# A fused transformer layer on eight cores: work moved at the seam between two attentions

## The chip, the cores and the metric

The kernel runs on the 8 cores of one Trainium2 chip. Each core computes 8 of the 64 sequences; the weights are repeated and no core talks to another. The metric is the device time in microseconds of the slowest core, the median of several runs. Engines are named as in the profile: PE is TensorE, DVE is VectorE, ACT is ScalarE, POOL is GpSimd, SP is SyncE, which here only issues DMA.

## What is computed

```python
h = tok(x)                       # image patches, 16 tokens of 256
h = concatenate([h, txt], axis=1)           # 16 + 128 = 144 tokens
h = h + attn(layernorm(h))       # attention 1: 16 heads of 16, plus residual
y = layernorm(h)
h = h + ffn(y)                   # attention 2, then experts
# ffn: x = y + attention(rmsnorm(y)); out = x + moe(rmsnorm(x))
#   attention: q = [q_nope | rope(q_rope)], k = [kv | rope(k_rope)], causal mask,
#              softmax(q k^T / 8) v, output projection Wo
#   moe: shared expert + top 2 of 8 experts, silu(x Wg) * (x Wu) Wd
```

The change touches the end of attention 1 (its last three sequences) and the start of attention 2 (its first two).

## The kernel before

Every engine has one hand-written program, and the order in which calls stand in it is the order in which that engine works. Semaphores order the engines among each other: `need(engine, sem, value)` and `wait_ge` hold an engine's whole queue. So a call that waits holds everything written behind it on its engine.

Attention 1 (the part `A`) loops over sequences s = 0 to 7, with n = s + 1 being scored while s is weighed. There are four groups of heads g = 0 to 3. For each, on PE: `scores_t(s, g)` and `scores_t_rem` (keys by queries, with the maxima of the rows already in), `scores(n, g)` and `scores_rem` (queries by keys of the next sequence, only for its maxima). DVE takes `maxima(n, g)` of these, `split_max(n, half)` cuts them into two bf16 parts, PE turns them (`turn_max`, L389), ACT copies them (`max_rows`), DVE spreads them (`spread_max`, L519). ACT's `exps(s, g)` follow each `scores_t`. `weigh(s, pair)` (L433, L436) multiplies the exponentials by the values, `out_even` (ACT) and `out_odd` (DVE) fetch the result into `ou` and `den`, `sums` shuffles the sums, `inv_sums` (ACT, L598 and L600) inverts them, `divide` (POOL, L645) makes `a_ot`. `fc(s - 1)` (L450) is the output projection, one sequence behind, and `residual(s - 1)` (DVE, L548) adds it to `h`.

Attention 2 (the part `B`) is prepared for its sequence 0 inside the last sequences of attention 1. `project_rope` (L884, 20 matmuls) and `project_nope` (L867, 16 matmuls) multiply the normed input `xr`; `rope_raw` (ACT, L1151 and L1152) copies the first into `b_raw`. The rotation is `turn` (DVE, a shuffle of `b_raw`, L1057), `times_cos` (L1225), `times_sin` (L1063) and `rotate` (L1069), the last three on POOL for sequence 0, while `times_sin` and `rotate` are on DVE for the others. `rope_short` and `rope_high` (ACT), `rope_low` and `keys_low` (POOL) split the rotated result. `nope_high` (ACT, L1142 and L1145) and `nope_low` (DVE, L1049) split the other part. SP then copies the four pieces into `b_stacks` by 16 DMAs in the order qnh, rhi, qnl, rlo (L804), each four waiting for its piece. `cast` (ACT, L1170) makes bf16 of them when all 16 have landed, and `B.scores` (L910, L913) needs the cast.

In the loop of attention 2, PE starts with `project_rope(n)`, then `scores(s, 0)`, `project_nope(n)`, scores 1 to 3 with `scores_rem`; DVE with `turn(n)`, `times_sin(n)`, `maxima`, `rotate(n)` and so on. Before sequence 0's maxima of attention 2 are turned (L938), DVE must be through all five `maxima` of it.

PSUM banks tie the two: `project_rope(1)` writes banks 4 and 5, which `weigh(7, 0)` used, and `B.scores_rem` writes bank 2, which `weigh(7, 1)` used.

## Time and profile before

| | us |
|---|---|
| median of 3 runs | 414.12 (413.34 to 414.48) |
| the profiled execution | 413.95 |
| its span on core 2, the slowest core | 412.1 |
| spans of cores 0 to 7 | 410.1, 411.2, 412.1, 408.9, 411.7, 409.1, 411.2, 409.1 |

Busy shares of core 2's span: PE 87%, DVE 59%, ACT 55%, POOL 40%. The chain that ended last lies 41% on PE, 16% on nothing that the profile shows ("issue"), 15% on DVE, 8% on POOL.

TensorE's granted clock from 140 to 150 us of each core's span, mean: core 0 0.66, core 1 0.78, core 2 0.66, core 3 0.66, core 4 0.72, core 5 0.66, core 6 0.73, core 7 0.66. From 60 to 140 us it is 1.00 on all of them, and from 160 to 400 us too.

Where things stand in core 2's time: attention 1 scores its last sequence (7) from 128 us, weighs it from 141.75 to 153, attention 2's first scores stand at 155.89, its first turned maxima at 165.23. The timelines give the start of an instruction or a run of them, its length, the engine, the line, what is written from what, and in brackets the idle time in front with what ended it.

### The profile page before, as it was taken

Reading aid. Unit: us, or ns where it says so; the run is one execution under the profiler, and the core shown is the slowest. Engines: PE = TensorE matmul, PEld = TensorE weight load, DVE = VectorE, ACT = ScalarE, POOL = GpSimd, SP = SyncE. Lnnn points to the kernel's source line nnn. Section 1 sums busy time; section 2 is a strip of 40 time slices with the busy share of each in tenths; the row PEclk is TensorE's granted clock in tenths of the full one; section 3 lists DMA queues with packets and bytes.
Section 4 is the critical chain, followed back from the end, with each engine's and each line's share of the span. In section 5 each row is a group of like instructions: output and inputs, shape, how many; then the busy total and the mean of one; then the engine's idle time right before and its main releaser. Section 6 shows DMA issues by size and latency. Waiting matters only on the chain.

```text
span 412.1 us, 9938 instructions; the slowest of 8 cores (408.9 to 412.1 us)
## 1 busy us (share of the span) xinstructions
PE 359.8 (87%) x3776; PEld 310.0 (75%) x3776; DVE 244.7 (59%) x679; ACT 225.6 (55%) x513; POOL 164.3 (40%) x193
## 2 busy tenths in 40 slices
PE   5577588889888778999799999989799989999996
PEld 4465466677666566788687878777579989998996
DVE  5162679888986927384847566654662543544433
ACT  1144266677665636668586777675555353343331
POOL 2165445564442435061716151424313732433331
PEclk9996599999999879999999999999999999999999
DMA  7967887434560131345242423313000000100101
GB/s 157 278 152 176 139 219 144 125 97 101 116 146 0 30 88 36 82 129 144 67 133 61 134 71 86 87 29 95 24 2 2 2 0 2 38 2 0 40 1 39
DMA packets 22527, 33.73 MB, mean 82 GB/s; under 512 B 5916, under 2 KB 14012, under 8 KB 22480
## 3 DMA queue, kind: packets, MB, share of 16 engines
q1 hardware_dynamic: 20896, 31.84, 30.8%
q0 software_dynamic: 864, 0.85, 2.0%
q8 instruction: 30, 0.49, 0.5%
q10 hardware_dynamic: 720, 0.41, 0.5%
q14 instruction: 17, 0.14, 0.1%
HBM read 18.54 MB, written 5.90 MB: 59 GB/s over the span
## 4 chain that ended last, share of the span: by engine, by line
PE 41%; issue 16%; DVE 15%; POOL 8%; ACT 7%; DMA 6%; SPq 6%; POOLq 0%; DVEq 0%; ACTq 0%
PE psum L1443 10%; PE psum L1468 5%; DMA a_spill<-a_part 4%; PE psum L1006 3%; SPq L804 3%; DMA h<-in_txt 2%; DVE b_nmax L1079 2%; PE psum L947 2%; PE psum L953 2%; PE psum L948 2%; PE psum L949 2%; PE psum L450 1%; DVE m_up L1486 1%; SPq L250 1%; PE psum L884 1%
## 5 line engine op out<-in xcount | busy, mean ns | idle before, releaser
L1443 PE MATMUL psum<-m_xn,m_up 128*128 128x384 f32 x324 | 61.5, 339 | 0.0
L1443 PEld LDWEIGHTS psum<-m_xn,m_up 128*128 128x128 f32 x324 | 56.3, 188 | 0.9 <-issue 0.6
L1639 POOL TENSOR_TENSOR m_hidden<-m_hidden,m_hidden 128x384 fp32r<-128x384 f32 x26 | 26.9, 1035 | 56.0 <-ACT m_hidden L1618 56.0
L1618 ACT ACTIVATE m_hidden<-m_hidden 128x384 fp32r<-128x384 f32 x26 | 13.7, 526 | 46.8 <-DVE m_hidden L1554 41.0
L1225 POOL TENSOR_TENSOR b_with_cos<-b_raw,b_rope_cos 128x720 f32<-128x720 f32 x8 | 13.7, 1718 | 63.2 <-ACT b_raw L1152 63.2
L1551 DVE TENSOR_TENSOR m_gated<-psum,m_silu 128x384 f32<-128x384 f32 x23 | 12.8, 558 | 40.2 <-PE psum L1443 25.8
L1468 PE MATMUL psum<-m_hidden,m_down 128*128 128x384 f32 x156 | 31.2, 336 | 0.0
L592 ACT ACTIVATE a_prob<-psum 128x576 f32<-128x576 f32 x32 | 20.8, 650 | 14.6 <-PE psum L420 14.2
L330 PE MATMUL psum<-a_xn,a_wqk 128*128 128x144 f32 x128 | 22.9, 336 | 5.5 <-DVE a_xn L465 3.2
L1468 PEld LDWEIGHTS psum<-m_hidden,m_down 128*128 128x128 f32 x156 | 27.5, 188 | 0.0
L495 DVE TENSOR_REDUCE a_nmax<-psum 128x4 f32<-128x576 f32 x32 | 24.1, 754 | 3.7 <-PE psum L377 3.1
L1186 ACT ACTIVATE b_prob<-psum 128x512 f32<-128x512 f32 x32 | 19.0, 594 | 13.3 <-PE psum L953 13.3
L1242 POOL TENSOR_TENSOR b_ot<-b_ouz,b_rz 128x576 f32<-128x576 f32 x8 | 14.8, 1845 | 27.2 <-ACT b_rz L1203 27.2
L330 PEld LDWEIGHTS psum<-a_xn,a_wqk 128*128 128x128 f32 x128 | 20.1, 225 | 7.1 <-issue 4.6
L1079 DVE TENSOR_REDUCE b_nmax<-psum 128x4 f32<-128x512 f32 x32 | 21.2, 681 | 2.8 <-PE psum L913 2.8
L1170 ACT ACTIVATE b_stack_b<-b_stacks 128x512 bf16<-128x512 f32 x32 | 18.2, 624 | 4.1 <-DMA b_stacks<-b_roped_lo 4.1
L1102 DVE COPY b_ouz<-psum 128x512 f32<-128x512 f32 x16 | 10.9, 684 | 15.1 <-PE psum L980 15.1
L867 PE MATMUL psum<-b_xr,b_wq_nope 128*128 128x144 f32 x128 | 17.7, 291 | 2.2 <-ACT b_raw L1152 1.4
L633 POOL TENSOR_TENSOR a_rest<-a_qk,a_part 128x288 f32<-128x288 f32 x16 | 12.0, 750 | 18.4 <-ACT a_part L572 18.1
L1006 PE MATMUL psum<-b_ot,b_wo 128*128 128x144 f32 x128 | 17.7, 292 | 1.1 <-POOL b_ot L1242 1.1
L948 PE MATMUL psum<-b_stacks,b_roped_hi 128*128 128x512 f32 x32 | 18.6, 582 | 0.0
L1611 ACT ACTIVATE m_silu<-psum 128x384 f32<-128x384 f32 x27 | 13.2, 488 | 9.9 <-PE psum L1443 9.8
(249 smaller groups left out, 1008.8 us busy)
## 6 DMA issues: line engine op xcount, KB each, us to landing
a_stacks<-a_spill SPq DMA_DIRECT2D x48, 144.0 KB, 3.8
a_spill<-a_part SPq DMA_DIRECT2D x32, 144.0 KB, 2.7
b_stacks<-b_nope SPq DMA_DIRECT2D x64, 72.0 KB, 2.0
b_stacks<-b_roped_hi SPq DMA_DIRECT2D x32, 72.0 KB, 2.0
b_stacks<-b_roped_lo SPq DMA_DIRECT2D x32, 72.0 KB, 2.0
m_raw_up<-in_up SPq DMA_DIRECT2D x4, 512.0 KB, 4.3
m_raw_down<-in_down SPq DMA_DIRECT2D x4, 256.0 KB, 4.3
h<-in_txt SPq DMA_DIRECT2D x2, 448.0 KB, 7.4
```

The costliest lines, as they stand in the source:

```text
L330: mm = pe.matmul(ps[:, qk_bank(n, which), t * T:(t + 1) * T], wqk[:, k, 2 * which + t, :], xn[n % STAGES][:, k, :], start=(k == 0), stop=( ...
L495: dve.tensor_reduce(nmax[:, 0, HPG * g:HPG * g + HPG].rearrange("p (b j) -> p b j", b=2), two_heads(b).rearrange("p b (j k) -> p b j k", j ...
L592: act.activation(prob[g % 2][:].rearrange("p (b j) q -> p b (j q)", b=2), two_heads(b), ACT.Exp, scale=HD1 ** -0.5)
L867: mm = pe.matmul(ps[:, first_bank(n) + g // 2, (g % 2) * T:(g % 2 + 1) * T], wq_nope[:, k, g, :], xr[:, k, :], start=(k == 0), stop=(k == ...
L948: pe.matmul(b, roped_hi[p][:, GROUPS, 0:P], q, start=False, stop=False)
L1006: mm = pe.matmul(ps[:, 6, t * T:(t + 1) * T], wo[:, G, t * P:(t + 1) * P], ot[:, G, :], start=(G == 0), stop=(G == GROUPS - 1))
L1079: dve.tensor_reduce(nmax[:, HPG * G:HPG * G + HPG], ps[:, G % 2, :].rearrange("p (m k) -> p m k", m=HPG), AX.X, ALU.max, negate=True).then ...
L1170: act.activation(stack_b[:, own, :], places(p)[:, own, 0:P].bitcast(F32), ACT.Copy).then_inc(sem["cast"], 1)
L1186: act.activation(prob_of(s, G)[:], ps[:, 4 + G % 2, :].rearrange("p (m q) -> p m q", m=HPG), ACT.Exp, scale=0.125).then_inc(sem["exp"], 1)
L1443: mm = pe.matmul(gu[b][w][:, 0:width], up_parts[a][:, i, k, w, :], xn_parts[p][x][:, k, :], start=(j == 0 and k == 0), stop=(j == 2 and k ...
L1468: mm = pe.matmul(y[t][:, 0:width], down_parts[a][:, i, t * P:(t + 1) * P], hidden_parts[b][x][:], start=(i == 0 and j == 0), stop=(i == AL ...
L1639: pool.tensor_tensor(hidden_parts[b][1][:], hidden[b][:], hidden_parts[b][0][:].bitcast(F32), ALU.subtract).then_inc(sem["lo"], 1)
```

## The change

It moves calls in the programs of four engines, at the last three sequences of attention 1 (s = 5, 6, 7 in the loop) and the first of attention 2, and adds one wait.

- PE: `project_rope(0)` in s = 5 and `project_nope(0)` in s = 6 stand behind the scores of group 3 instead of ahead of them. In s = 7, `weigh(7, 0)` stands behind the scores of group 2 and `fc(6)` behind those of group 3; `project_rope(1)` follows `fc(6)`, ahead of `weigh(7, 1)`. The wait of attention 2 for the last `ou` moves from its first scores to its `scores_rem`.
- DVE: `turn(0)` stands at the head of s = 6; in s = 7 `residual(6)` and `turn(1)` stand behind `sums(7, 0)`, ahead of `out_odd(7, 1)`.
- ACT: `rope_short(0)` stands ahead of exps (6,3), `rope_high(0)` ahead of `nope_high(0)`; in s = 7 two casts of attention 2 and `rope_raw(1)` stand ahead of `out_even(7, 1)`. `out_even(s, 0)` waits for `a_ot` of the sequence before.
- POOL: `times_cos(0)` stands ahead of `divide(5)`; `rope_low(0)` and `keys_low(0)` move from s = 7 to s = 6, behind `add_norm(7)`.

```diff
@@ def out_even(act, s, i):
         act.wait_ge(sem["pv"], GROUPS * s + 2 * i + 1)
+        if i == 0:
+            need(act, sem["ot"], s)
@@ scores (B), scores_rem (B)
-            if s == 0:
-                pe.wait_ge(first_sem["ou_even"], PAIRS * seqs)
-                pe.wait_ge(first_sem["ou_odd"], PAIRS * seqs)
...
+        if s == 0:
+            pe.wait_ge(first_sem["ou_even"], PAIRS * seqs)
+            pe.wait_ge(first_sem["ou_odd"], PAIRS * seqs)
@@ tensor
-                    elif s > 0:
+                    elif 0 < s < last:
                         A.fc(pe, s - 1, b_sem["xc"] if b < 2 else b_sem["nb"], min(b + 1, 2))
-                    if s == last:
-                        pe.wait_ge(b_sem["vout"], 1)
-                    A.weigh(pe, s, p, 0)
+                    if s < last:
+                        A.weigh(pe, s, p, 0)
                     A.scores_t(pe, s, 2)
...
                     if m < seqs:
                         A.project_qk(pe, m, 0)
+                    elif s == last:
+                        pe.wait_ge(b_sem["vout"], 1)
+                        A.weigh(pe, s, p, 0)
+                    A.scores_t(pe, s, 3)
+                    if n < seqs:
+                        A.scores(pe, n, 3)
+                    A.scores_t_rem(pe, s, 3)
+                    if n < seqs:
+                        A.scores_rem(pe, n, 3)
+                    if m < seqs:
+                        A.project_qk(pe, m, 1)
                     elif m == seqs:
...
                         B.project_rope(pe, 0)
                     elif n == last:
                         B.project_nope(pe, 0)
-                    A.scores_t(pe, s, 3)
...
+                    else:
+                        A.fc(pe, s - 1, b_sem["nb"], 2)
+                        B.project_rope(pe, 1)
                     A.weigh(pe, s, p, 1)
...
-                    if n < seqs:
+                    if 1 < n < seqs:
                         B.project_rope(pe, n)
@@ vector
+                    if n == last:
+                        B.turn(dve, 0)
                     if n < seqs:
                         A.maxima(dve, n, 0)
...
-                    if n == last:
-                        B.turn(dve, 0)
-                    if s > 0:
+                    if 0 < s < last:
                         A.residual(dve, s - 1, 1 - p)
                     A.out_odd(dve, s, 0)
                     A.sums(dve, s, 0)
+                    if s == last:
+                        A.residual(dve, s - 1, 1 - p)
+                        B.turn(dve, 1)
@@ scalar
+                    elif n == last:
+                        B.rope_short(act, 0, 0)
                     A.exps(act, s, 3)
...
                     elif n == last:
+                        B.rope_high(act, 0, 0)
                         B.nope_high(act, 0)
-                        B.rope_short(act, 0, 0)
+                    else:
+                        B.cast(act, 0, 0, 0)
+                        B.cast(act, 0, 0, 1)
+                        B.rope_raw(act, 1)
                     A.out_even(act, s, 1)
@@ gpsimd
+                    if n == last:
+                        pool.wait_ge(b_sem["weights"], B.WEIGHTS)
+                        B.times_cos(pool, 0)
                     if s > 0:
                         A.divide(pool, s - 1)
...
-                        B.times_cos(pool, 0)
                         B.times_sin(pool, 0)
                         B.rotate(pool, 0, 0)
...
                     if n < seqs:
                         A.add_norm(pool, n, 1 - p)
+                    if n == last:
+                        B.rope_low(pool, 0, 0)
+                        B.keys_low(pool, 0, 0)
```

On PE in s = 6, from the turning of the maxima (L389, L390) to `weigh(6, 1)` (L433), before:

```order
L390 MATMUL psum<-a_place,a_nmax_parts 128x16
L867 MATMUL psum<-b_xr,b_wq_nope 128x144 [waits a_exp,b_raw]
L867 MATMUL psum<-b_xr,b_wq_nope 128x144 x7
L410 MATMUL psum<-a_stacks 128x144 [waits a_max,a_rows]
L410 MATMUL psum<-a_stacks 128x144 x3
```

and now:

```order
L390 MATMUL psum<-a_place,a_nmax_parts 128x16
L410 MATMUL psum<-a_stacks 128x144 [waits a_max,a_rows]
L410 MATMUL psum<-a_stacks 128x144 x3
L368 MATMUL psum<-a_stacks 128x144 [waits a_ou_odd,a_ou_even]
L368 MATMUL psum<-a_stacks 128x144 x3
L420 MATMUL psum<-a_stacks,a_keys_rem 32x144 x4
L377 MATMUL psum<-a_stacks 32x144 x4
L869 MATMUL psum<-b_xr,b_wq_nope 128x144 [waits a_exp,b_raw]
```

The nope projection moved behind the scores of group 3, which wait for DVE's maxima (`a_max`).

On ACT at the end of s = 7, from the last exponentials of attention 1 to the casts of attention 2, before:

```order
L593 ACTIVATE a_probrem<-psum 128x144
L525 ACTIVATE a_ou<-psum,a_half 128x144 [waits a_pv]
L526 ACTIVATE a_den<-psum,a_half 128x144
L598 ACTIVATE a_z<-a_z 128x288 [waits a_z]
L600 ACTIVATE a_rz<-a_z 128x288 [waits a_lnz]
L1170 ACTIVATE b_stack_b<-b_stacks 128x512 [waits b_stack]
```

and now:

```order
L1172 ACTIVATE b_stack_b<-b_stacks 128x512 [waits b_stack]
L1172 ACTIVATE b_stack_b<-b_stacks 128x512
L1153 ACTIVATE b_raw<-psum 128x432 [waits b_v,b_qr]
L1154 ACTIVATE b_raw<-psum 128x288
L527 ACTIVATE a_ou<-psum,a_half 128x144 [waits a_pv]
L528 ACTIVATE a_den<-psum,a_half 128x144
L600 ACTIVATE a_z<-a_z 128x288 [waits a_z]
```

The first two casts and the copy of `b_raw` moved ahead of the last fetch of attention 1, and of its sums.

On DVE from the last `sums` to attention 2's first `maxima` (L1079, now L1081), before:

```order
L541 STREAM_SHUFFLE a_z<-a_den 128x144
L1056 MEMSET b_waited 1x1 [waits b_raw]
L1057 STREAM_SHUFFLE b_swapped<-b_raw 128x720
L1063 TENSOR_TENSOR b_swapped<-b_swapped,b_rope_sin 128x720 [waits b_swap]
L1079 TENSOR_REDUCE b_nmax<-psum 128x4 [waits b_s]
```

and now:

```order
L1058 MEMSET b_waited 1x1 [waits b_raw]
L1059 STREAM_SHUFFLE b_swapped<-b_raw 128x720
L535 SCALAR_TENSOR_TENSOR a_den<-psum,a_half,a_den 128x144 [waits a_pv,a_ou_even]
L536 SCALAR_TENSOR_TENSOR a_ou<-psum,a_half,a_ou 128x144
L542 MEMSET waited 1x1 [waits a_ou_odd]
L543 STREAM_SHUFFLE a_z<-a_den 128x144
L1065 TENSOR_TENSOR b_swapped<-b_swapped,b_rope_sin 128x720 [waits b_swap]
```

`out_odd(7, 1)` and `sums(7, 1)` now stand between the shuffle of `b_raw` and the product with the sine.

## Rows read from the trace of the kernel before

**Rows 1.** Chain of waits, core 2, 139 to 165: start us, us, what.

```profile
144.55 0.81 POOL a_ot L645
...
157.12 0.97 DVE b_swapped L1057 x2
```

**Rows 2.** Timeline of PE, core 2: start us, us, line, idle before and releaser.

```profile
122.15 2.20 PE L884 MATMUL psum<-b_xr,b_wq_rope 128*128 128x144 f32 x16 [0.46 <-ACT a_probrem L593]
...
126.46 0.76 PE L433 MATMUL psum<-a_probrem,a_vrem 128*128 128x144 f32 x4 [0.87 <-ACT a_probrem L593]
...
131.32 1.25 PE L450 MATMUL psum<-a_ot,a_fcw 128*128 128x144 f32 x8 [0.40 <-POOL a_ot L645]
...
135.50 2.20 PE L867 MATMUL psum<-b_xr,b_wq_nope 128*128 128x144 f32 x16 [0.79 <-ACT a_probrem L593]
137.53 0.41 PE L410 MATMUL psum<-a_stacks 128*128 128x144 bf16 x4
...
145.40 2.29 PE L450 MATMUL psum<-a_ot,a_fcw 128*128 128x144 f32 x8 [1.03 <-POOL a_ot L645]
```

**Rows 3.** Timeline of DVE, core 2.

```profile
122.43 0.29 DVE L497 TENSOR_REDUCE a_nmax_rem<-psum 128x1 f32<-128x144 f32 x1
...
128.35 0.37 DVE L533 SCALAR_TENSOR_TENSOR a_den<-psum,a_half,a_den 128x144 f32<-128x144 f32 x1 [1.12 <-ACT a_den L526]
...
129.04 0.31 DVE L541 STREAM_SHUFFLE a_z<-a_den 128x144 f32<-128x144 f32 x1
...
133.31 0.17 DVE L506 TENSOR_TENSOR a_nmax<-a_nmax_rem,a_quadrant 128x8 f32<-128x8 f32 x1
...
136.80 0.29 DVE L497 TENSOR_REDUCE a_nmax_rem<-psum 128x1 f32<-128x144 f32 x1
137.12 2.22 DVE L519 COPY a_stacks<-a_nt 32x576 bf16<-32x576 bf16 x2
...
158.12 1.51 DVE L1063 TENSOR_TENSOR b_swapped<-b_swapped,b_rope_sin 128x720 f32<-128x720 f32 x1
```

**Rows 4.** Instructions of L512 on DVE, core 2: count, ns min/median/max, first and last start.

```profile
L512 DVE TENSOR_TENSOR a_nmax_parts<-a_nmax,a_nmax_parts x16: 174/176/653, 42.4 to 140.8; 128x16 bf16<-128x16 f32 x16
```

**Rows 5.** Timeline of POOL, core 2.

```profile
130.47 0.79 POOL L645 TENSOR_TENSOR a_ot<-a_ou,a_rz 128x288 f32<-128x288 f32 x1 [4.41 <-ACT a_rz L600]
...
134.85 1.71 POOL L1063 TENSOR_TENSOR b_swapped<-b_swapped,b_rope_sin 128x720 f32<-128x720 f32 x1 [1.92 <-DVE b_swapped L1057]
136.65 1.71 POOL L1069 TENSOR_TENSOR b_roped<-b_swapped,b_with_cos 128x720 f32<-128x720 f32 x1
```

**Rows 6.** Timeline of ACT, core 2.

```profile
139.14 0.72 ACT L1142 ACTIVATE b_nope_b<-psum 128x288 bf16<-128x288 f32 x2
139.90 0.68 ACT L1145 ACTIVATE b_nope<-b_nope_b 128x576 fp32r<-128x576 bf16 x1
...
155.22 1.13 ACT L1170 ACTIVATE b_stack_b<-b_stacks 128x512 bf16<-128x512 f32 x2
```

**Rows 7.** SP's queue, core 2, and the landing of b_stacks from 138 to 176.

```profile
140.60 2.54 SPq L804 DMA_DIRECT2D b_stacks<-b_nope  x4
...
148.75 2.50 SPq L804 DMA_DIRECT2D b_stacks<-b_roped_lo  x4
...
DMA to landing us min/median/max: 1.9/2.0/3.1
```

**Rows 8.** Stages of core 2: us, busy by engine, granted clock, DMA share, GB/s.

```profile
136.00:142.00 6.00, 4.31 (x55) 3.42 (x55) 5.69 (x13) 3.54 (x9) 3.52 (x4) 0.98 0.03 7
142.00:148.00 6.00, 4.96 (x31) 4.19 (x29) 2.69 (x12) 3.17 (x8) 3.17 (x4) 0.50 0.49 121
```

**Rows 9.** The same view of core 4.

```profile
138.00:144.00 6.00, 3.55 (x52) 2.32 (x50) 5.55 (x19) 5.56 (x14) 1.48 (x3) 1.00 0.19 48
...
146.00:150.00 4.00, 4.00 (x31) 3.17 (x30) 0.70 (x3) 0.65 (x2) 1.62 (x3) 0.50 0.43 106
```

More of the change, by code:

```diff
@@ L1985, in _ @@
                         A.project_qk(pe, m, 0)
-                    elif m == seqs:
-                        pe.wait_ge(b_sem["weights"], B.WEIGHTS)
-                        pe.wait_ge(b_sem["tables"], B.TABLES)
-                        pe.wait_ge(b_sem["const"], B.CONST)
-                        B.project_rope(pe, 0)
-                    elif n == last:
-                        B.project_nope(pe, 0)
+                    elif s == last:
+                        pe.wait_ge(b_sem["vout"], 1)
+                        A.weigh(pe, s, p, 0)
                     A.scores_t(pe, s, 3)
@@ L2000, in _ @@
                         A.project_qk(pe, m, 1)
+                    elif m == seqs:
+                        pe.wait_ge(b_sem["weights"], B.WEIGHTS)
+                        pe.wait_ge(b_sem["tables"], B.TABLES)
+                        pe.wait_ge(b_sem["const"], B.CONST)
+                        B.project_rope(pe, 0)
+                    elif n == last:
+                        B.project_nope(pe, 0)
+                    else:
+                        A.fc(pe, s - 1, b_sem["nb"], 2)
+                        B.project_rope(pe, 1)
                     A.weigh(pe, s, p, 1)
@@ L2154, in _ @@
                     n, m, p = s + 1, s + 2, s % 2
-                    if n < seqs:
+                    if 1 < n < seqs:
                         B.turn(dve, n)
@@ L2258, in _ @@
                         A.qk_out(act, m, 0)
+                    elif n == last:
+                        B.rope_short(act, 0, 0)
                     A.exps(act, s, 3)
@@ L2271, in _ @@
                         A.second_part(act, m, 0)
-                    elif n == last:
-                        B.rope_high(act, 0, 0)
                     if n < seqs:
@@ L2279, in _ @@
                         A.inv_sums(act, last)
-                    B.cast(act, s, p, 0)
-                    B.cast(act, s, p, 1)
-                    if n < seqs:
+                    else:
+                        B.cast(act, s, p, 0)
+                        B.cast(act, s, p, 1)
+                    if 1 < n < seqs:
                         B.rope_raw(act, n)
@@ L2384, in _ @@
                     if n == last:
-                        pool.wait_ge(b_sem["weights"], B.WEIGHTS)
-                        B.times_cos(pool, 0)
                         B.times_sin(pool, 0)
                         B.rotate(pool, 0, 0)
-                    elif s == last:
+                    if n < seqs:
+                        A.add_norm(pool, n, 1 - p)
+                    if n == last:
                         B.rope_low(pool, 0, 0)
                         B.keys_low(pool, 0, 0)
-                    if n < seqs:
-                        A.add_norm(pool, n, 1 - p)
                     if k < seqs:
```

## The prediction

> **What bounds the kernel now.** Everything that the change touches lies between 118 and 166 us of core 2, the slowest core, so I read that stretch and nothing else. First the chain of waits [rows 1]: it is no single engine. It passes through a_ot, divided on POOL at 144.55, and enters attention 2 at the shuffle of b_raw on DVE at 157.12. From there it stays on DVE until 165.2, where the maxima of sequence 0 are turned, and then on PE. So what the change is worth is how much earlier or later DVE can start times_sin(1), at 158.12 now [rows 3]; behind it stand the same DVE and PE rows as before. Then the timelines by engine [rows 2 to 7], each for what ends the wait in front of an instruction. The reader is to see two things. SP takes 16 issues to fill b_stacks0, from 140.60 to 151.25, and each lands 2.0 us after its issue [rows 7], so the stack is complete at about 152.6; ACT casts it only at 155.22 [rows 6], having first done the last sums. That is **2.6 us of slack**. And TensorE's granted clock is 0.50 from about 142 to 148 on core 2 and from about 145 to 152 on core 4 [rows 8, 9], that is 1.2 instead of 2.4 GHz.
>
> **The change part by part**, on core 2's clock, (s,g) being sequence and head group.
>
> *Rope projection behind the last scores of sequence 5.* PE now waits for maxima (6,2), over at 122.72 [rows 3], instead of exps (5,2). Scores take 0.9 us (137.53 to the start of the next group, as for (6,3)), project_rope(0), 20 matmuls, 2.5 (project_nope has 16 and takes 2.03, 135.50 to 137.53), so weigh(5,1) starts at 126.15 instead of 126.46 [rows 2]: the 0.87 us in front of it is filled, but 0.6 us of new waiting stands ahead. Gain 0.3 us. b_raw of sequence 0 is ready as before, near 127.1.
>
> *Shuffle of b_raw to the head of DVE's sequence 6, cosine ahead of the division.* The cosine is hidden in POOL's idle time before 130.5. The shuffle (0.97 [rows 1]) now stands before maxima (7,0) instead of behind split_max, so DVE's sum is unchanged and everything between is that much later. times_sin can start at 131.0, behind the division (130.47 + 0.79 - 0.3), and not at 134.85; it and rotate take 1.71 each [rows 5], so rotate now runs from 132.75 to 134.45. This meets split_max (7,0), whose first operation with two SBUF inputs would start at 133.31 + 0.97 - 0.3 = 133.98 [rows 3]. That such an operation waits for POOL is in the rows: the like one of L512 took 653 ns once, when POOL ran, against 176 [rows 4], and two copies of L519 took 2.22 us at 137.12, under rotate and add_norm, where 0.6 is usual [rows 3]. So DVE loses **0.5 us** here. The page "SBUF — State Buffer" of the Trainium skill (section "SBUF: two separate sides") says that a DVE operation with two SBUF inputs and a GpSimd operation that reads SBUF exclude each other for the whole instruction. The trace agrees, with the 653 ns; were it not so, the term would be 0.
>
> *Nope projection behind scores (6,3).* This is the part that decides. Before, project_nope(0) ran at 135.50, while DVE was still at maxima (7,2), which end at 137.09 [rows 2, 3]. Scores (6,3) need those maxima. With the new order PE has nothing to do from the turning of the maxima (about 135.4) until 137.09 - 0.3 + 0.5 = 137.3: **a new gap of 2 us**, and about 0.5 us ahead of the turning. Then scores (0.9), then project_nope(0) at 138.2, against 135.50: 2.7 later. The projection takes 2.2, ACT's nope_high 0.72 and 0.68 with 0.1 between [rows 6]: it ends at 141.9. In before ACT was busy with exps (6,3) and was done at 140.58 [rows 6]. So SP begins the stack **1.3 us later**, and its 16 issues move as a block: complete at 153.95.
>
> *fc(6) behind the last scores, weigh(7,0) ahead of it.* weigh(7,0) no longer waits for the division and for fc(6) (145.40, 2.29 us at 1.2 GHz [rows 2]) and starts at about 145.4 instead of 147.5. The new wait of out_even for a_ot costs nothing: a_ot is written at 145.35 [rows 1]. project_rope(1) follows fc(6) and ends near 152, even at the low clock by 154.5; weigh(7,1) follows it. All of this lies under the landing of the stack. The gain of 2 to 3 us on PE is thus real and off the path.
>
> *The entry to attention 2.* The two casts now wait for the stack alone: 153.95 against 155.22, 1.27 earlier. They and rope_raw(1) then run as before, so b_raw comes 1.3 us earlier, and with it the shuffle (157.12 now [rows 1]). But out_odd (7,1) and sums (7,1), 1.05 us together (the same pair stands at 128.35 to 129.35 [rows 3]), now stand between the shuffle and times_sin. -1.27 + 1.05 gives **-0.2 us** for times_sin(1), with TensorE at full clock. project_nope(1), casts 2 and 3 (0.5 us later, behind the last sums) and fc(7) have room under DVE's row.
>
> *The clock.* Before the fall on core 2, PE was never idle for more than 0.9 us at once, but busy for only 4.31 of 6 us [rows 8]; core 4 had 3.55 of 6 [rows 9], and every core has such a fall (the table of clocks above). The new gap of 2 us with the 0.5 beside it makes a thinner stretch than these. I expect the fall to come there, between 136.5 and 139.5, on most cores. Eight matmuls of 128x144 in f32 took 1.25 us at 2.4 GHz and 2.29 at 1.2 [rows 2]; project_nope(0) has 16, so a fall before it starts adds 2 x 1.04 = **2.1 us** to SP's start. The bounds are 0 (no fall, or one behind the projection) and 2.1; for the slowest of eight cores the upper end is nearer. Sum: -0.2 + 2.1 = **+1.9 us**.
>
> *A second fall.* PE then waits about 1.5 us for the first cast and 0.5 for b_raw. Where the clock falls again, project_nope(1) and scores (0,1) to (0,3) run at 1.2 GHz: 2.1 us more for the projection, most of which DVE's sin, maxima and rotate (3 us) cover. 0 to 1.3 us, and I take 0 for the point and keep it for the range.
>
> The page "TensorE: Matmul & The Clock Gate" (section "HAM oscillation — how this bites in real kernels") warns only of idle gaps longer than its monitor's window. The trace differs: the clock fell here with no gap over 0.9 us [rows 2, 8]. By that rule the clock would stay up and the sum would be -0.2, the first rival below.
>
> The profiled execution took 413.95 us (span 412.1 and 1.85 around it), 0.17 under the median of 414.12. -0.2 to +1.9 on it carries over to the median one to one, since from 165 us PE and DVE follow each other without slack for the next 25 us: 414.1 + 1.9 = **416.0 us**.
>
> **The rivals.** *No harm from the clock*: it stays up, or falls behind the projection, as now. For it: the fall of cores like 4 came only after 144 [rows 9]. Against it: the gap. Time 414.1 - 0.2 = 413.9, up to 414.9 where it catches half the projection. *Faster*: the clock does not fall at all between the attentions, since fc's wait is gone and PE is denser behind 138. Then cores that fell late (as 4) win about 1 us more than core 2, and split_max slips past rotate (0.5): 414.1 - 0.2 - 0.5 - 0.9 = 412.5. For it speaks that weigh(7,0) and scores (7,2) now stand without fc's idle 1.0; against it the same gap. *Much slower*: both falls in full, 414.1 + 1.9 + 1.3 = 417.3; it decides from the point where PE is left idle over about 2 us before the first cast. *That the stack is not the bound*: if the casts still begin behind other work, the 1.05 us of out_odd and sums add alone, 415.2.
>
> **How the numbers follow.** Forecast (fall ahead of or in project_nope(0), with or without part of the second) 0.50; both falls in full 0.08; casts held by other work 0.04; no harm 0.26; faster 0.12. A measurement here tells 0.3%, 1.24 us, from no change: faster is under 412.9, slower over 415.4. The forecast's own range, 415.0 to 417.3, puts nearly all of its chance into slower; the next to last case and small parts of the others into the same. Faster 0.12, same 0.30, slower 0.58. The range of 8 in 10 goes from 413.2 (most of no harm) to 417.6.
>
> **What would show it.** In the profile of the changed kernel: PE idle for 1.5 to 2 us before scores (6,3), ended by DVE's maxima; granted clock 0.50 from about 138 and not 142; the projection at L869 at 2.6 us or more later than 135.5; the first issue of b_stacks at 141.9 (no fall) or 144 (fall) against 140.60; ACT waiting for DMA before the first cast, and not for DVE's a_z; out_odd between shuffle and sin. Split_max in sequence 6 longer than 0.17 us at its first row. The prediction is wrong if maxima (7,2) end before 136.5, if the granted clock stays at 1.00 until 141, or if the first cast is not ended by the DMA.

## The result, and the profile after

The changed kernel took **416.02 us** (median of 6 runs, 415.76 to 417.42), beside 414.40 us for the kernel before on the same chip: ratio 1.0052, 95% interval 1.0034 to 1.0070. It is slower by about half a per cent. In a few executions one die of the chip shows a lower clock and the time is some per cent longer; they are left out of every median in this document. The execution that was profiled took 417.42 us; its slowest core was core 4.

```profile
span 415.6 us, 9945 instructions; the slowest of 8 cores (411.3 to 415.6 us)
PE 42%; issue 20%; DVE 19%; POOL 8%; ACT 7%; DMA 2%; ACTq 0%; POOLq 0%; DVEq 0%
L1172 ACT ACTIVATE b_stack_b<-b_stacks 128x512 bf16<-128x512 f32 x32 | 18.2, 623 | 9.5 <-DMA b_stacks<-b_roped_lo 9.5
```

These are the page's head, the summary of its chain, and the group of attention 2's casts. What to see: ACT now stands idle for 9.5 us in front of casts until the DMA has landed. In the page of before it was 4.1:

```profile
L1170 ACT ACTIVATE b_stack_b<-b_stacks 128x512 bf16<-128x512 f32 x32 | 18.2, 624 | 4.1 <-DMA b_stacks<-b_roped_lo 4.1
```

Cores start at different moments, so I count from a **mark** in attention 1 that the change leaves alone: the second group of `b_sqs` against `ones_avg` (a group is two matmuls). Two spans matter from there: the **seam**, to the first `turn_max` of attention 2 (its maxima are turned, and scores follow), and the **step**, from that to the second one. The mark on core 2, from the timelines of PE, before:

```profile
121.12 0.51 PE L854 MATMUL psum<-b_sqs,ones_avg 128*128 128x144 f32 x2
```

After, the rest of PE's timeline on core 2 beside [rows 2]:

```profile
121.86 0.51 PE L856 MATMUL psum<-b_sqs,ones_avg 128*128 128x144 f32 x2
...
126.98 0.65 PE L433 MATMUL psum<-a_probrem,a_vrem 128*128 128x144 f32 x4
...
134.66 0.41 PE L410 MATMUL psum<-a_stacks 128*128 128x144 bf16 x4 [0.55 <-DVE a_nmax_rem L497]
...
138.06 0.64 PE L410 MATMUL psum<-a_stacks 128*128 128x144 bf16 x4 [2.18 <-DVE a_nmax_rem L497]
...
139.47 3.10 PE L869 MATMUL psum<-b_xr,b_wq_nope 128*128 128x144 f32 x16
...
147.91 1.18 PE L433 MATMUL psum<-a_probrem,a_vrem 128*128 128x144 f32 x4 [1.31 <-DVE b_v L1076]
...
150.97 1.50 PE L450 MATMUL psum<-a_ot,a_fcw 128*128 128x144 f32 x8
```

Since the mark moved by 0.74 (121.12 to 121.86), 0.74 is to be taken from every time of after on core 2. `weigh(5,1)` at 126.98 is then 0.22 earlier than in [rows 2]. The new gap is there, 2.18 us, ended by DVE's maxima, with 0.55 ahead of it. Behind it the scores took 0.64 instead of 0.41, and the nope projection 3.10 instead of 2.20, the larger part of it at half clock. The stages of core 2 and of core 4 (columns as in [rows 8]):

```profile
134.00:138.00 4.00, 1.25 (x22) 0.74 (x18) 3.81 (x15) 2.50 (x6) 2.35 (x3) 0.98 0.01 4
138.00:141.00 3.00, 2.94 (x22) 2.52 (x23) 2.92 (x5) 1.52 (x3) 2.04 (x3) 0.50 0.00 0
141.00:144.00 3.00, 2.85 (x34) 2.35 (x32) 1.00 (x4) 1.37 (x4) 0.00 (x0) 0.95 0.00 0
...
148.00:152.00 4.00, 4.00 (x34) 2.84 (x35) 0.95 (x5) 2.13 (x6) 0.07 (x1) 0.57 0.50 120
```

```profile
134.00:138.00 4.00, 1.87 (x35) 1.14 (x34) 3.81 (x14) 2.44 (x6) 2.50 (x2) 1.00 0.02 4
138.00:145.00 7.00, 6.32 (x36) 5.81 (x36) 3.87 (x9) 2.32 (x6) 2.46 (x3) 0.51 0.00 0
```

PE was busy for 1.25 of 4 us on core 2, and the granted clock went to 0.50, the level of 1.2 GHz, at 138; it came back at about 141 and fell once more near 148. On core 4 it stayed at 0.50 for nearly all of 138 to 145. So it was everywhere: five cores fell twice for 3.4 us, at 16.0 to 16.7 and 26.2 to 27.0 behind the mark; cores 3, 4 and 5 fell at 15.7 to 15.8 for 6.8 us, and again at 36.1 to 36.3 for 3.4. Before, each core fell once, for 6.8 us: cores 0, 2 and 7 at 20.5 to 20.7, the five others at 22.5 to 23.6, inside an idle time of 2.1 us in which PE waited for POOL's `a_ot` ahead of `fc(6)`. The Trainium skill, page "TensorE: Matmul & The Clock Gate" (section "HAM oscillation — how this bites in real kernels"), names idle gaps of PE as what brings its clock down. This trace agrees as to the place: on all eight cores the fall came in the gap of 2.17 to 2.18 us or up to 0.5 us behind it. That a long gap is not the only way, core 2 of before shows, where none in this stretch was over 0.9 us ahead of the fall. The idle time of the five others, on core 4 of before (mark at 121.02, fall at 144.3):

```profile
145.30 2.29 PE L450 MATMUL psum<-a_ot,a_fcw 128*128 128x144 f32 x8 [2.08 <-POOL a_ot L645]
```

DVE, POOL, ACT and SP of core 2, beside [rows 3, 5, 6, 7]:

```profile
134.54 0.62 DVE L506 TENSOR_TENSOR a_nmax<-a_nmax_rem,a_quadrant 128x8 f32<-128x8 f32 x1
...
137.62 0.29 DVE L497 TENSOR_REDUCE a_nmax_rem<-psum 128x1 f32<-128x144 f32 x1
...
159.07 0.35 DVE L535 SCALAR_TENSOR_TENSOR a_den<-psum,a_half,a_den 128x144 f32<-128x144 f32 x1
...
159.96 0.90 DVE L1065 TENSOR_TENSOR b_swapped<-b_swapped,b_rope_sin 128x720 f32<-128x720 f32 x1
```

```profile
133.44 1.71 POOL L1071 TENSOR_TENSOR b_roped<-b_swapped,b_with_cos 128x720 f32<-128x720 f32 x1
...
158.24 1.72 POOL L1227 TENSOR_TENSOR b_with_cos<-b_raw,b_rope_cos 128x720 f32<-128x720 f32 x1 [10.17 <-ACT b_raw L1154]
```

```profile
156.30 1.15 ACT L1172 ACTIVATE b_stack_b<-b_stacks 128x512 bf16<-128x512 f32 x2 [4.37 <-DMA b_stacks<-b_roped_lo]
...
160.09 0.44 ACT L600 ACTIVATE a_z<-a_z 128x288 f32<-128x288 f32 x1 [1.38 <-DVE a_z L543]
160.56 0.44 ACT L602 ACTIVATE a_rz<-a_z 128x288 f32<-128x288 f32 x1
160.91 1.13 ACT L1172 ACTIVATE b_stack_b<-b_stacks 128x512 bf16<-128x512 f32 x2
...
162.98 0.68 ACT L1147 ACTIVATE b_nope<-b_nope_b 128x576 fp32r<-128x576 bf16 x1
...
176.39 1.15 ACT L1172 ACTIVATE b_stack_b<-b_stacks 128x512 bf16<-128x512 f32 x2 [2.71 <-DMA b_stacks<-b_roped_lo]
```

```profile
144.06 2.53 SPq L806 DMA_DIRECT2D b_stacks<-b_nope  x4
...
163.69 2.42 SPq L806 DMA_DIRECT2D b_stacks<-b_nope  x4
```

Three things are to be seen. SP starts the stack at 144.06, 22.20 behind the mark, against 19.48 in [rows 7]. `L506` took 0.62 beside POOL's rotate, where 0.17 is usual [rows 3]; the product with the sine took 0.90, not 1.51, since POOL's cosine was over when it began. And the part I had not looked at: ACT waits 1.38 us for the last sums of attention 1 (`a_z`), and behind that wait stand casts 2 and 3, the `nope_high` of sequence 1 and, through it, SP's second stack, at 163.69. In before the same places read:

```profile
160.13 0.68 ACT L1145 ACTIVATE b_nope<-b_nope_b 128x576 fp32r<-128x576 bf16 x1
...
173.24 1.15 ACT L1170 ACTIVATE b_stack_b<-b_stacks 128x512 bf16<-128x512 f32 x2 [0.87 <-DMA b_stacks<-b_roped_lo]
```

From the first cast to the end of that `nope_high` it is 160.81 - 155.22 = 5.59 us before and 163.66 - 156.30 = 7.36 after. Means over the eight cores, in us behind the mark; the last column goes from the first to the eighth turning of maxima in attention 2:

```
kernel    SP starts stack   first cast   seam (range)            step (range)            seven steps
before    19.48             34.64        44.63 (44.07 to 45.01)  18.17 (18.14 to 18.30)  132.02
after     22.68             34.84        45.09 (44.44 to 45.77)  19.53 (19.20 to 20.13)  133.94
```

So the loss has two places: +0.46 in the seam and +1.36 in the step that follows it. The later steps give nothing back; all seven are longer by 1.92. These are means of one execution of each kernel, and that of the changed kernel took 417.42 us, 1.4 above its median, so they show places and do not add up to the difference of the medians, 1.6 us.

### The profile page after: what moved, and what is told of

Its sections match the earlier page's. It is cut to its first block, busy times and chain, and to the rows that moved or that the text cites. A ratio compares the mean times of both kernels' runs of the same rounds, so it can differ in the third digit from the quotient of the medians.

```text
span 415.6 us, 9945 instructions; the slowest of 8 cores (411.3 to 415.6 us)
## 1 busy us (share of the span) xinstructions
PE 360.5 (87%) x3776; PEld 311.2 (75%) x3776; DVE 245.2 (59%) x679; ACT 225.6 (54%) x513; POOL 163.4 (39%) x193
## 4 chain that ended last, share of the span: by engine, by line
PE 42%; issue 20%; DVE 19%; POOL 8%; ACT 7%; DMA 2%; ACTq 0%; POOLq 0%; DVEq 0%
PE psum L1445 10%; PE psum L1470 5%; PE psum L1008 4%; DVE b_nmax L1081 2%; DMA e_pos<-in_pos 2%; PE psum L330 2%; PE psum L949 2%; PE psum L955 2%; PE psum L950 2%; PE psum L951 2%; DVE b_roped L1071 1%; DVE a_nmax L495 1%; DVE m_up L1488 1%; POOL a_rest L635 1%; PE psum L979 1%
## 5 line engine op out<-in xcount | busy, mean ns | idle before, releaser
L594 ACT ACTIVATE a_prob<-psum 128x576 f32<-128x576 f32 x32 | 20.8, 650 | 11.8 <-PE psum L420 11.5
L1081 DVE TENSOR_REDUCE b_nmax<-psum 128x4 f32<-128x512 f32 x32 | 21.0, 675 | 1.6 <-PE psum L912 1.6
L869 PE MATMUL psum<-b_xr,b_wq_nope 128*128 128x144 f32 x128 | 20.7, 323 | 1.2 <-ACT b_raw L1154 1.1
L869 PEld LDWEIGHTS psum<-b_xr,b_wq_nope 128*128 128x128 f32 x128 | 19.0, 218 | 2.1 <-ACT b_raw L1154 1.9
L909 PE MATMUL psum<-b_masks,ident 128*128 128x512 bf16 x32 | 12.4, 387 | 8.4 <-DVE b_nmax L1081 4.5
```

What stands on the lines that cost most here:

```text
L594: act.activation(prob[g % 2][:].rearrange("p (b j) q -> p b (j q)", b=2), two_heads(b), ACT.Exp, scale=HD1 ** -0.5)
L869: mm = pe.matmul(ps[:, first_bank(n) + g // 2, (g % 2) * T:(g % 2 + 1) * T], wq_nope[:, k, g, :], xr[:, k, :], start=(k == 0), stop=(k == ...
L1081: dve.tensor_reduce(nmax[:, HPG * G:HPG * G + HPG], ps[:, G % 2, :].rearrange("p (m k) -> p m k", m=HPG), AX.X, ALU.max, negate=True).then ...
```

## The experiments

**The nope projection ahead of the scores again, in the changed kernel** (x1_nope_ahead), and **behind them, alone, in the kernel before** (x4_before_nope_behind).

```diff
@@ x1_nope_ahead: tensor, against the changed kernel
                     if m < seqs:
                         A.project_qk(pe, m, 0)
+                    elif n == last:
+                        B.project_nope(pe, 0)
                     elif s == last:
...
-                    elif n == last:
-                        B.project_nope(pe, 0)
-                    else:
+                    elif s == last:
                         A.fc(pe, s - 1, b_sem["nb"], 2)
@@ x4_before_nope_behind: tensor, against the kernel before
-                    elif n == last:
-                        B.project_nope(pe, 0)
                     A.scores_t(pe, s, 3)
...
                     if m < seqs:
                         A.project_qk(pe, m, 1)
+                    elif n == last:
+                        B.project_nope(pe, 0)
                     A.weigh(pe, s, p, 1)
```

> The changed kernel with project_nope(0) alone put back ahead of the scores (6,3). Theory: this move makes the gap on PE and the late stack. With it undone PE has no gap of 2 us before these scores, the clock does not fall there, nope_high ends about 2.8 us earlier, the first cast of attention 2 comes about 2.5 us earlier, and the time is 413.3 (2.7 less than the change's 416.0). Rival (the order at the entry of attention 2 on ACT and DVE is what costs): SP starts earlier, but the time stays within 0.5 us of 416.0.

> The kernel before with one edit of the change alone: project_nope(0) behind the scores (6,3). Theory: PE is idle for about 2 us before these scores, the clock falls during or before the projection, scores_t(7,0) waits 1 to 3 us longer for nope_low; 415.4 to 417. Rival (the entry's order is the cause): 414.4, as before.

Measured: x1 414.76 us, ratio to before 0.9987 (0.9963 to 1.0011); x4 416.74 us, 1.0039 (1.0014 to 1.0065). In x1 SP starts at 20.46 and the seam is 43.20 on the mean, 1.9 less than after; the step stays at 19.58. In x4 the seam is 47.08, 2.45 more than before, and the step 18.25. So the order of the projection is the cause of a loss of about 2 us in the seam, in either surrounding, and has nothing to do with the step. The time of x1 was expected at 413.3; it came to 414.76.

How x4 loses differs from what I had written for the changed kernel. From its timelines of core 2, PE and then ACT:

```profile
134.14 0.51 PE L410 MATMUL psum<-a_stacks 128*128 128x144 bf16 x4 [2.53 <-DVE a_nmax_rem L497]
...
135.43 3.34 PE L867 MATMUL psum<-b_xr,b_wq_nope 128*128 128x144 f32 x16
...
145.05 2.29 PE L450 MATMUL psum<-a_ot,a_fcw 128*128 128x144 f32 x8 [2.18 <-POOL a_ot L645]
```

```profile
153.95 0.44 ACT L598 ACTIVATE a_z<-a_z 128x288 f32<-128x288 f32 x1 [1.07 <-DVE a_z L541]
...
154.77 1.13 ACT L1170 ACTIVATE b_stack_b<-b_stacks 128x512 bf16<-128x512 f32 x2
```

The first cast waits for the last sums, not for the stack, which has landed 2.2 us earlier on this core: the late projection makes `weigh(6,1)` late, then the division, then `fc(6)` (2.18 us of waiting), which x4 still has ahead of `weigh(7,0)`. The changed kernel has cut that chain: its cast waits for the DMA alone. Put side by side, the four kernels are a table:

```
seam / step (us)                 projection ahead   projection behind
rest of the kernel as before     44.63 / 18.17      47.08 / 18.25
rest of the kernel as changed    43.20 / 19.58      45.09 / 19.53
```

The rest of the change wins 1.4 to 2.0 us in the seam and loses 1.3 to 1.4 in the step. The projection's order costs 1.9 to 2.5.

How much of that is the delay and how much the clock? The same gap without a fall stands in core 1 of x5 (an experiment further on, which leaves PE as changed). ACT and SP there:

```profile
140.04 0.81 ACT L1164 ACTIVATE b_roped_hi<-b_roped_b 128x720 fp32r<-128x720 bf16 x1
141.53 0.71 ACT L1144 ACTIVATE b_nope_b<-psum 128x288 bf16<-128x288 f32 x2 [0.68 <-PE psum L869]
...
142.98 2.48 SPq L806 DMA_DIRECT2D b_stacks<-b_nope  x4
```

SP starts 20.76 behind the mark there, 0.3 us behind the 20.46 of x1; in the changed kernel it starts at 22.68 on the mean. So in the changed kernel the order costs 0.3 us of plain delay and 1.9 by the clock, and core 1's seam of 43.26 is that of x1. This split rests on one core. The delay is so small because the change also put `rope_high(0)`, 0.8 us, ahead of `nope_high(0)` on ACT: with the projection ahead (x1), ACT is still at `rope_high` when the projection is done, and with the projection behind it fills most of the wait.

**The gap filled** (x2_gap_filled): the changed kernel with 16 matmuls more, a nope projection whose result nobody reads, where PE had the gap (`False` leaves out the signal at its end).

```diff
+                    elif n == last:
+                        B.project_nope(pe, 0, False)
                     elif s == last:
                         pe.wait_ge(b_sem["vout"], 1)
```

> The changed kernel with the 16 matmuls of project_nope(0) run once more in the gap ahead of the scores (6,3); their result is overwritten by the real ones, so the order is kept and only PE's idle time is filled. Theory: the granted clock stays at 1.00 through project_nope(0), its 16 matmuls take 2.2 us instead of 3.1 to 4.2, the first DMA of the stack starts 0.3 us earlier on cores where the fall was short and 1.3 us on the others, time 415.0 to 415.6. Rival (the clock costs nothing here): 416.0. A third, that the filler itself delays the scores: over 416.3.

Measured: 416.46 us, 1.0048 (1.0013 to 1.0082): the time came out against the theory and is not told apart from the changed kernel's 1.0052. The execution that was profiled took 417.64 us. On six cores there was no fall in the gap, and SP started at 21.25, where the changed kernel starts at 22.2 to 23.3; the seam was 43.6 to 43.7 on five of them, 45.5 on core 0, which fell at 33.7 for 6.8 us. On cores 1 and 7 the clock fell twice: at 2.8, through the rope projection (its 16 matmuls took 3.90 us), and again at 16.4 to 16.5, through the filler; the real projection behind it ran at full clock. Core 1:

```profile
121.01 3.90 PE L887 MATMUL psum<-b_xr,b_wq_rope 128*128 128x144 f32 x16
...
134.76 3.87 PE L869 MATMUL psum<-b_xr,b_wq_nope 128*128 128x144 f32 x16 [0.62 <-ACT a_probrem L595]
...
139.31 2.23 PE L869 MATMUL psum<-b_xr,b_wq_nope 128*128 128x144 f32 x16
```

SP starts at 24.59 on these two, 3.3 us later than on the others. Of that, 1.7 was there when the filler began (16.33 behind the mark for 14.67), from the first fall, which came 13 us ahead of the filler, and 1.7 is the filler at half clock. Their seam was 47.5 and 47.2. The step was 20.71 on the mean, longer than in any other kernel here; on core 2 SP's second stack was cast 13.8 us after its first issue (160.86 to 174.66), where after took 12.7. Why those issues were slower stays open. What follows: with the gap filled, six cores of eight had no fall there, where with the gap open all eight had one, and five of the six gained 1.4 to 1.5 us of seam. But the filler did not pay in time: it costs 0.5 us at SP even at full clock (21.25 against 20.76), a core that falls all the same runs it at half clock, and the step was longer.

**The shuffle of `b_raw` back behind `split_max`** (x3_turn0_back).

```diff
-                    if n == last:
-                        B.turn(dve, 0)
                     if n < seqs:
                         A.maxima(dve, n, 0)
...
                     else:
                         B.v_out(dve, 0, 0)
+                    if n == last:
+                        B.turn(dve, 0)
```

> The changed kernel with the shuffle of b_raw of sequence 0 put back behind split_max (7,0) on DVE. Theory (DVE's two-input operation waits for POOL's rotate): L506 in sequence 6 takes 0.17 us again instead of 0.6, maxima (7,2) end 0.5 us earlier; but ACT's first split of the rotated result then stands waiting ahead of exps (6,3), about 1 us, which gives the gain back: 415.5 to 416.5. Rival (the early shuffle is what pays in this change): over 417.

Measured: 416.15 us, 1.0017 (0.9997 to 1.0038). On core 2 the row of `L506` is short again:

```profile
131.14 0.17 DVE L506 TENSOR_TENSOR a_nmax<-a_nmax_rem,a_quadrant 128x8 f32<-128x8 f32 x1
```

POOL's product with the sine starts at 132.68 there, behind it. SP starts at 21.8 to 22.0 and not at 22.2 to 23.3. So the wait is confirmed as POOL's, and it moved SP by 0.4 (the cores whose fall was short started at 22.2 to 22.3); in the seam, 45.06 against 45.09, nothing of it is left, and three of these eight cores fell once more, at 36.7 to 37.3, with seams of 45.7 to 45.9 against 44.3 to 44.9 on the others. The section "SBUF: two separate sides" of the page "SBUF — State Buffer" of the Trainium skill states the exclusion of DVE and GpSimd; 0.62 beside 0.17 agrees with it.

**The last inverse of attention 1 behind the `nope_high` of sequence 1, on ACT** (x5_sums_later), and **this together with the projection ahead** (x6_nope_ahead_sums_later).

```diff
                 for s in range(seqs):
                     n, m, p = s + 1, s + 2, s % 2
-                    if s == 0:
-                        A.inv_sums(act, last)
-                    else:
+                    if s > 0:
                         B.cast(act, s, p, 0)
                         B.cast(act, s, p, 1)
...
                         B.nope_high(act, n)
+                        if s == 0:
+                            A.inv_sums(act, last)
```

> The changed kernel with one ACT call moved: inv_sums(7), which waits for DVE's last shuffle of sums, stands behind casts 2 and 3, the last cast and nope_high(1) instead of ahead of them. Theory: with the change the second stack of attention 2 starts 1.5 us later behind the first turned maxima than before, because these four calls queue behind inv_sums, and that makes the step from the first to the second turned maxima 19.5 us instead of 18.15. With the edit this step is 18.2 and the time 414.7 (1.3 less than 416.0); the seam ahead stays near 45 us. Rival (the step is longer because of the low clock or of the DMA itself): step and time unchanged.

> Both edits: project_nope(0) ahead of the scores (6,3) and inv_sums(7) behind nope_high(1). Theory: the two costs lie one behind the other and add: seam 42.9 us, next step 18.2 to 18.5, time 413.4. Rival (a later wait takes what the second edit gives): 414.5, as with the first edit alone.

Measured: x5 417.00 us, 1.0039 (1.0017 to 1.0062); x6 414.03 us, 0.9955 (0.9920 to 0.9991). The kernel before stood at 415.64 on that chip. The step fell to 18.27 in x5 and 18.39 in x6, as expected; the time of x5 did not show it clearly beside the changed kernel's 1.0052 from another chip. So the four kernels of this pair of edits were run on one chip, 12 runs each, beside 414.35 us for the kernel before. They are no new programs: x9 is the changed kernel, x10 is x5, x11 is x1 and x12 is x6.

> The changed kernel itself, as the first cell of a table of two by two on one chip: nope projection behind or ahead of the last scores, last inverse of the sums ahead of or behind the rest of attention 2's entry on ScalarE. Theory (both orders cost, each on its own step): 1.005 of the kernel before. Rival (the inverse costs its step but what follows absorbs it): the same here.

> Second cell: only the inverse moved back. Theory: the step between the first two turned maxima is 18.2 us instead of 19.5 and the time 1.3 us under the first cell, ratio 1.002. Rival: the step is shorter and the time is not, ratio 1.004 to 1.005, since what follows absorbs it.

> Third cell: only the nope projection moved back. Theory: 2.0 us less to the first turned maxima, 2 us less in time, ratio 1.000. Rival (the seam is absorbed later): above 1.002.

> Fourth cell: both moved back. Theory: the gains add, 3.3 us under the first cell, ratio 0.997. Rival (one of the two is absorbed by the other): 1.3 to 2 us under it, ratio 1.000 to 1.002.

```
kernel                          time us   ratio to before (95%)      seam    step    seven steps
x9   as changed                 416.56    1.0033 (1.0012 to 1.0055)  45.48   19.27   133.64
x10  inverse moved              414.86    1.0018 (0.9997 to 1.0040)  45.26   18.35   132.32
x11  projection moved           414.49    1.0000 (0.9974 to 1.0025)  42.99   19.63   133.53
x12  both moved                 413.04    0.9963 (0.9940 to 0.9986)  43.42   18.25   132.42
```

By the medians the inverse gives 1.7 us, the projection 2.1 and both 3.5, against 1.3, 2.0 and 3.3 expected; by the ratios to before it is 0.6, 1.4 and 2.9. So the gains add within what these runs can tell, and neither absorbs the other. That the inverse alone counts is the weakest of the three, since the intervals of x9 and x10 overlap; but 10 of 12 runs of x9 are over 416 us and only 2 of 12 of x10, and in the step its 0.9 to 1.4 us stand in both pairs. The seven steps keep 1.1 to 1.3 us of it, so what follows does not absorb it, and that rival falls. On core 2 of x10 ACT reads:

```profile
157.73 1.17 ACT L1172 ACTIVATE b_stack_b<-b_stacks 128x512 bf16<-128x512 f32 x2
...
160.38 0.69 ACT L1147 ACTIVATE b_nope<-b_nope_b 128x576 fp32r<-128x576 bf16 x1
160.97 0.43 ACT L600 ACTIVATE a_z<-a_z 128x288 f32<-128x288 f32 x1
...
173.53 1.15 ACT L1172 ACTIVATE b_stack_b<-b_stacks 128x512 bf16<-128x512 f32 x2 [0.45 <-DMA b_stacks<-b_roped_lo]
```

The inverse comes when `a_z` is long there, so the 1.38 us of waiting are gone, and from the first cast (155.45) to the end of `nope_high` it is 5.6 us again, as before the change.

**`nope_high(0)` ahead of `rope_high(0)` as well** (x7_nope_high_first), and **on top of that the old order of the entry** (x8_entry_order_back).

```diff
@@ x7, x8: scalar, against x6
                     elif n == last:
-                        B.rope_high(act, 0, 0)
                         B.nope_high(act, 0)
+                        B.rope_high(act, 0, 0)
@@ x8: scalar, against x7
-                    else:
-                        B.cast(act, 0, 0, 0)
-                        B.cast(act, 0, 0, 1)
-                        B.rope_raw(act, 1)
                     A.out_even(act, s, 1)
                     if m < seqs:
                         A.second_part(act, m, 0)
+                    elif s == last:
+                        B.cast(act, 0, 0, 0)
+                        B.cast(act, 0, 0, 1)
+                        B.rope_raw(act, 1)
@@ x8: vector
-                        B.turn(dve, 1)
...
                     A.sums(dve, s, 1)
+                    if s == last:
+                        B.turn(dve, 1)
```

> x6 with ACT's nope_high(0) ahead of rope_high(0) again, as in the kernel before. Theory: SP's first DMA of the stack waits for nope_high alone, so it starts 0.8 to 1.0 us earlier (19.5 us behind the reference point, as before), and since the stack now sets the first cast, the cast and the time follow: 412.6. Rival (out_even or another call holds the cast then): 413.4.

> x7 with the entry's order put back: ACT's out_even (7,1) ahead of the two casts, and DVE's out_odd (7,1) and sums (7,1) ahead of the shuffle of b_raw of sequence 1. Theory: these calls then run while the stack is landing, and times_sin follows the shuffle at once; 0.4 to 1.0 us earlier than x7: 411.9. Rival (they cover a wait of times_sin for POOL's cosine, so nothing is won): 412.6, with L1065 of DVE 1.5 us long instead of 0.9.

Measured: x7 **413.65 us**, 0.9953 (0.9937 to 0.9969); x8 414.32 us, 0.9973 (0.9939 to 1.0006). In x7 SP starts at 19.78, 0.7 earlier than in x6, and the seam is 42.44. It is faster than the kernel before and the changed one. Against x6 it gains 1.0 us in the seam; in time the two are not told apart, so the 412.6 expected was not reached. x8 reached neither 411.9 nor 412.6; the 1.5 us of `L1065` that its rival named did come (1.51 on core 2, 0.89 in x7). In x8 the first cast depends on the clock: on three cores it did not fall, and the cast came at 31.9 to 32.1 as in x7; on five it fell at 23.3 to 23.7 for 6.8 us, and the cast came at 34.0 to 34.2. From ACT's timelines of x8, core 2 (no fall) and core 0 (a fall):

```profile
152.99 1.15 ACT L1172 ACTIVATE b_stack_b<-b_stacks 128x512 bf16<-128x512 f32 x2 [0.57 <-DMA b_stacks<-b_roped_lo]
```

```profile
155.63 0.38 ACT L527 ACTIVATE a_ou<-psum,a_half 128x144 f32<-128x144 f32 x1 [5.14 <-PE psum L436]
...
156.18 1.15 ACT L1172 ACTIVATE b_stack_b<-b_stacks 128x512 bf16<-128x512 f32 x2
```

On core 0 ACT waits 5.14 us for `weigh(7,1)`, ahead of which `fc(6)` took 2.29 us at half clock and the rope projection 2.59, partly at it (1.25 and 2.12 on core 2), and the casts stand behind. In x7 cores that fell at the same moment cast at 31.8 to 32.3. So this is what the casts ahead of `out_even` are worth: 2 us on a core that falls there, nothing on one that does not.

## Why the prediction was right or wrong, point by point

The time and its direction came as forecast, 416.0 and 416.02 us. The way there did not: the seam, for which I had +1.9, grew by 0.46, and the step behind it, for which I had nothing, by 1.36. That the two errors nearly cancel is luck.

- **"project_nope(1), casts 2 and 3 (0.5 us later, behind the last sums) and fc(7) have room under DVE's row."** This step failed. In its place the runs show +1.36 us in the step to the second turning of the maxima. I had asked whether casts 2 and 3 are in time for the scores that use them, which they are. What had no room is what stands behind them on the same queue: `nope_high(1)`, from which SP's second stack hangs, and that stack's landing ends the next step (x5, x10: the step is 18.3 and 18.4 when the inverse stands behind it). "PE and DVE follow each other without slack for the next 25 us" was wrong for the same reason: the second stack's landing ends a wait there, 0.87 us of ACT's idle time before and 2.71 after.
- **The gap and the projection's delay**, right as far as the sum goes: 2.18 and 0.55 us of idle time, and a projection that starts at 17.2 to 17.6 behind the mark against 14.38, so 2.8 to 3.2 later, the upper values with the scores at half clock. The delay of SP at full clock was +1.3. One core of x5, core 1, had no fall there and shows it alone: 20.76 against 19.48. What I gave no price is `rope_high(0)` ahead of `nope_high(0)` on ACT, which alone holds SP by 0.7 and the seam by 1.0 (x6 to x7). Behind the late projection it is hidden, so the sum was right; but of the 1.3 only 0.3 comes back when the projection alone is put ahead again. I also read 140.58 as the end of exps (6,3); it is the end of `nope_high(0)` [rows 6].
- **The fall of the clock**, right in place, and +2.1 was near the mean of 1.9: SP started at 22.2 to 22.3 on five cores, whose fall lasted 3.4 us, and at 23.3 on the three where it lasted 6.8. Against 20.76 that is 1.5 and 2.5. The upper bound of 2.1 was passed, since on those three the scores ahead of the projection ran at half clock too.
- **The slack of 2.6 us**, right on core 2 (14.62 us from SP's start to the cast before, 12.24 after). But it was read on a core that fell early. On five of the eight cores of before the fall began 2 to 3 us later and lasted into the last scores of attention 1 (to 151.1 on core 4); the cast came at 34.9 to 35.0 there, the slack was 3.1 to 3.5, and the cast in the changed kernel hardly moves (34.64 to 34.84 on the mean).
- **"-1.27 + 1.05"**: the casts did get free of the last sums. The 1.05 of `out_odd` and sums was too much: from cast to turning it is 10.01 us before and 10.25 after on core 2, 0.24. The product with the sine started 0.76 later behind the cast but took 0.61 less, since POOL's cosine no longer ran beside it (in x8, with the old order, it takes 1.51 again). This is the same mutual wait of DVE and POOL that I had used for `L506`; I did not use it here. With this and the slack, the seam grew by 0.46 and not by 1.9.
- **The shuffle's 0.5**: 0.45 at `L506` (0.62 for 0.17), as named; 0.4 at SP in x3, and nothing at the seam.
- **The rope projection's 0.3**: 0.22 on core 2.
- **`weigh(7,0)` at 145.4**: it came at 147.17 (147.91 less 0.74), held by a wait that I had not named, DVE's `b_v` (1.31 us). It costs nothing on the path.
- **The second fall**, point 0: on five cores it lay under the landing and cost nothing (cores of x5 and x9 without it cast at 34.5 to 34.9 too). A further fall, at 36.7 to 37.5 in some executions, costs 0.7 between cast and turning (10.97 for 10.24 us), inside the 0 to 1.3 I had allowed; on two of the three cores of x3 and both of x9 the step is then shorter, 18.3 to 18.8 us.

Of the rivals, "no harm from the clock" falls with the fall on all eight cores, and "the stack is not the bound" with the first cast, which comes 0.02 us behind the landing on every core. "Faster" asked for no fall at all; that did not come in the changed kernel, but with the projection ahead three of the eight cores of x7 had none.

## What to carry to other kernels

When an instruction with a wait is put ahead of others on an engine, follow everything behind it on that queue to the next transfer that it feeds, one stage further than the place where the change is; the loss here came out 18 us after it. Independent work on TensorE belongs where the engine would otherwise wait for another. Moved behind that wait it comes later, and the engine's clock can fall in the gap that is left, which here cost more than the delay. And read a slack on a core of each kind: cores of one execution here differed by 0.9 us in where it ended.

## What the runs showed of the hardware that I had not expected

- The granted clock fell for 3.4 us in the changed kernel, and not only for 6.8 us as before; three cores had the long one in the same execution, and core 3 of x6 had one of 10.2 us. In x5, core 1 went through the same gap with no fall at all.
- The same gap of work thus gives SP starts of 20.8, 22.3 and 23.3 us behind the mark from one and the same program: the clock alone is worth 2.5 us here, more than most edits of this study.
- Of the four groups of four transfers that make a stack, three mostly take SP 2.4 to 2.5 us each, and one takes longer: 2.8 to 3.7 us in the first two stacks of both kernels on every core, up to 3.95 in x2. It is not always the same group, and why was not tried.
